# An eleventh ring slot for streamed expert weights, and the experts' first bias and gelu moved behind the transposition

**Profile.** The page is one execution under the profiler, slowest core; times in us unless marked ns, Lnnn a source line. Parts: engine busy times, 40 slices in busy tenths (PEclk is TensorE's granted clock), DMA queues, the critical chain, the costliest instruction groups (busy, mean ns, idle before and its releaser), DMA issues.

```text
span 429.2 us, 7096 instructions; the slowest of 8 cores (420.2 to 429.2 us)
## 1 busy us (share of the span) xinstructions
PE 326.2 (76%) x2876; PEld 257.3 (60%) x2876; DVE 177.2 (41%) x353; ACT 121.7 (28%) x302; POOL 86.0 (20%) x143
## 2 busy tenths in 40 slices
PE   7773666666889878878865675566695898889997
PEld 7763555665778545455542344333483698589996
DVE  0464999699967211010000000000169635816101
ACT  2659369546501210101000000000133002334330
POOL 2830365356710000000000000001065201200000
PEclk9998589869899999999988988889598899999999
DMA  7979995954979899999999999999999500000000
GB/s 195 251 270 204 298 324 183 223 143 141 303 242 297 261 300 337 339 344 337 343 337 340 332 343 335 338 344 322 220 228 235 139 2 2 0 2 2 0 2 14
DMA packets 18732, 95.20 MB, mean 222 GB/s; under 512 B 4100, under 2 KB 5483, under 8 KB 10636
## 3 DMA queue, kind: packets, MB, share of 16 engines
q1 hardware_dynamic: 18700, 94.75, 72.9%
HBM read 94.54 MB, written 0.20 MB: 221 GB/s over the span
## 4 chain that ended last, share of the span: by engine, by line
DMA 37%; PE 31%; DVE 18%; SPq 5%; issue 5%; ACT 3%; DVEq 0%; ACTq 0%
PE ps L1520 29%; DMA arena<-in_e_w 26%; DMA arena<-bc_rows 6%; DMA bc_rows<-arena 3%; DVE arena L1255 3%; DMA arena<-in_e_b 2%; SPq L584 2%; DVE arena L1247 2%; SPq L571 2%; SPq L577 1%; ACT ps L963 1%; DVE arena L1218 1%; PE ps L1528 1%; ACT arena L853 1%; DVE arena L559 1%
## 5 line engine op out<-in xcount | busy, mean ns | idle before, releaser
L1520 PE MATMUL ps<-arena 128*32 128x192 f32 (+12 forms) x2072 | 199.0, 391 | 57.7 <-DMA arena<-in_e_w 20.3
L1520 PEld LDWEIGHTS ps<-arena 128*32 128x32 f32 (+10 forms) x2072 | 143.2, 136 | 100.0 <-issue 79.0
L1356 DVE COPY arena<-ps 128x384 f32<-128x384 f32 x32 | 16.3, 552 | 139.1 <-PE ps L1756 139.1
L853 ACT ACTIVATE arena<-ps 128x384 f32<-128x384 f32 (+9 forms) x56 | 22.7, 444 | 173.9 <-PE ps L1520 151.0
L1520 PE MATMUL ps<-arena,ident 128*128 128x196 f32 (+1 forms) x204 | 51.7, 412 | 25.4 <-POOL arena L757 19.6
L1520 PEld LDWEIGHTS ps<-arena,ident 128*128 128x128 f32 (+1 forms) x204 | 42.3, 229 | 32.4 <-POOL arena L757 22.6
L1520 PE MATMUL ps<-ident 128*128 128x128 f32 x448 | 60.1, 289 | 1.6 <-POOL ident L701 1.6
L1520 PEld LDWEIGHTS ps<-ident 128*128 128x128 f32 x448 | 56.7, 202 | 5.7 <-issue 3.9
L757 POOL TENSOR_TENSOR arena<-arena 128x784 f32<-128x784 f32 x22 | 41.2, 1873 | 51.4 <-DVE arena L1255 51.4
L1255 DVE TENSOR_TENSOR_SCAN arena<-ps,arena 128x784 f32<-128x784 f32 x24 | 42.5, 1776 | 0.0
L963 ACT ACTIVATE ps<-arena 128x192 f32<-128x192 f32 x96 | 34.9, 413 | 20.2 <-DVE arena L1255 20.2
(11 more groups left out here) (203 smaller groups left out, 189.8 us busy)
## 6 DMA issues: line engine op xcount, KB each, us to landing
arena<-in_e_w SPq DMA_DIRECT2D x63, 1152.0 KB, 27.7
arena<-bc_rows SPq DMA_DIRECT2D x16, 392.0 KB, 10.8
arena<-in_mlp_w SPq DMA_DIRECT2D x10, 576.0 KB, 15.3
arena<-in_e_w SPq DMA_DIRECT2D x2, 576.0 KB, 36.1
arena<-in_patches SPq DMA_DIRECT2D x2, 294.0 KB, 5.0
arena<-in_tok_w SPq DMA_DIRECT2D x2, 288.0 KB, 4.4
arena<-in_fwd_w_in SPq DMA_DIRECT2D x1, 576.0 KB
arena<-in_bwd_w_in SPq DMA_DIRECT2D x1, 576.0 KB
```

The lines of the kernel that those rows point to most:

```text
L853: act.activation(dst, src, func, **kw).then_inc(s.taken["act"], 1)
L1356: dve.tensor_copy(hidT[:, 3 * odd:3 * odd + 3, :].rearrange("p k n -> p (k n)"), place(s_hT, i, 128, 384)).then_inc(s_hT.taken["dve"], 1)
L1520: return pe.matmul(dst, lhsT, rhs, start=start, stop=stop)
```

**Timings so far.**

- time, median of 3 runs (lowest to highest): 427.27 us (427.04 to 430.41)
- the profiled execution: its time, and the span of its slowest core: 430.88 us, 429.2 us (cores 420.2 to 429.2)
- PE busy: 326.2 us (76%)
- DVE, ACT, POOL busy: 177.2, 121.7, 86.0 us
- DMA moved: 95.20 MB, mean 222 GB/s
- chain that ended last, by engine: DMA 37%, PE 31%, DVE 18%, SPq 5%, issue 5%
- of it, DMA arena<-in_e_w (expert weights): 26%
- of it, DMA arena<-bc_rows and bc_rows<-arena: 6% and 3%
- SyncE waits for PE before issuing w1 (L577) and w2 (L584): 54.7 and 25.4 us
- three groups of experts in a row: VectorE's copy in the chain starts at: 146.56, 153.53, 160.51 us
- POOL MEMSET of 128x192 (L770), mean of one: 258 ns

**Reference program.**

```
def _L0_ffn_ref(x, phi, scale, w1, b1, w2, b2):      # N = 64 experts, D = 192, H = 768
    xn = _l2norm(x, axis=2)
    phin = scale * _l2norm(phi, axis=0)
    logits = jnp.einsum('bmd,dnp->bmnp', xn, phin)
    d = jax.nn.softmax(logits, axis=1)
    c = jax.nn.softmax(logits.reshape(b_, m_, n_ * p_), axis=-1).reshape(b_, m_, n_, p_)
    xs = jnp.einsum('bmd,bmnp->bnpd', xn, d)
    h = jax.nn.gelu(jnp.einsum('bnpd,ndh->bnph', xs, w1) + b1[None, :, None, :], approximate=False)
    ys = jnp.einsum('bnph,nhd->bnpd', h, w2) + b2[None, :, None, :]
    return jnp.einsum('bnpd,bmnp->bmd', ys, c)
...
h = _L0_tok_ref(x, L0_tok_W)
h = h + _L0_attn_ref(_layernorm(h), ...)             # Mamba, both directions
h = h + _L0_ffn_ref(_layernorm(h), ...)              # the 64 experts
h = h + _L1_attn_ref(_layernorm(h), ...)             # bi-WKV
h = h + _L1_ffn_ref(_layernorm(h), ...)              # attention, MLP, 4 experts
```

**Patch.** The ring has 11 slots in place of 10, and five of them (EARLY_SLOTS) lie ahead of the Mamba block's buffers. The room comes from a smaller scratch area of the software descriptors, from tables of the bias that are gone, and from buffers laid over each other. The loads into slots over the Mamba block are issued one by one, each after the work that frees just that half slot. Of the state rows of the first direction all B rows are read first, and then the C rows; in the second direction they are mixed. The second direction's store no longer has to land before the pair after it is issued.

The first bias is not split any more (three loads of 192 KB become one of 192 KB, already transposed; b1_cast and b1_rest and eight bias matmuls per group are gone). The hidden rows are taken out without gelu, one half by ScalarE, the other by VectorE; after the transposition VectorE adds the bias for the images' own columns alone, and ScalarE applies gelu to these. The columns of others in hidT stay zero from one memset, which GpSimd does once xs has been taken out, ahead of its memsets of xs_own. The regions of the later weights move to slots 0 to 3.

```diff
-RING = 10
-EARLY_SLOTS = 4
+RING = 11
+EARLY_SLOTS = 5
+DGE_SCRATCH = 1024
...
-            for k in range(PARTS):
-                load("b1", b1_all[PAIRS * k:PAIRS * (k + 1)], a["e_b1"])
...
             load("wout", b2_all, a["e_b2"])
+            load("b1", b1T.rearrange("p g o m q -> p (g o m q)"), a["e_b1"])
...
                 sp.dma_start(bc_rows[s], proj[s][32:64]).then_inc(rows_stored, 16)
+                if s > 0:
+                    pair_load(EARLY_SLOTS - 1)
                 sp.wait_ge(rows_stored, 16 * (s + 1))
-                if s > 0:
-                    s_xp.wait_filled(sp, 1)
-                    pair_load(EARLY_SLOTS)
-                for p in range(QUADS):
+                order = ((0, 0), (1, 0), (2, 0), (3, 0), (0, 1), (1, 1), (2, 1), (3, 1)) if s == 0 else \
+                    ((0, 0), (1, 0), (0, 1), (2, 0), (1, 1), (3, 0), (2, 1), (3, 1))
+                for p, is_c in order:
...
             w2_load(1)
-            for p in range(2, EARLY_SLOTS):
+            for p in range(2, EARLY_SLOTS - 1):
                 pair_load(p)
             state_rows(1)
+            pair_load(EARLY_SLOTS)
+            w1_load(EARLY_SLOTS + 1)
+            s_z.wait_filled(sp, 2 * DC - 1)
+            w2_load(EARLY_SLOTS + 1)
+            w1_load(EARLY_SLOTS + 2)
+            sp.wait_ge(du_ready, 4)
+            sp.wait_ge(dA_ready, UNITS)
+            sp.wait_ge(summed, UNITS + 1)
+            w2_load(EARLY_SLOTS + 2)
+            w1_load(EARLY_SLOTS + 3)
             sp.wait_ge(z_ready, 2 * DC)
-            sp.wait_ge(du_ready, 4)
-            pair_load(EARLY_SLOTS + 1)
-            sp.wait_ge(dA_ready, UNITS)
-            sp.wait_ge(summed, UNITS)
-            pair_load(EARLY_SLOTS + 2)
-            sp.wait_ge(summed, ALL_UNITS - QUADS)
-            sp.wait_ge(times_b, ALL_UNITS - QUADS + 1)
-            sp.wait_ge(b1_split, PARTS)
-            pair_load(EARLY_SLOTS + 3)
-            s_out.wait_filled(sp, 0)
-            for p in range(EARLY_SLOTS + 4, RING):
-                pair_load(p)
-            for g in range(RING // 2, NG):
-                for p in (2 * g, 2 * g + 1):
-                    w1_load(p)
+            sp.wait_ge(times_b, ALL_UNITS - 3)
+            sp.wait_ge(times_c, ALL_UNITS - 3)
+            w2_load(EARLY_SLOTS + 3)
+            sp.wait_ge(times_b, ALL_UNITS - 1)
+            sp.wait_ge(times_c, ALL_UNITS - 2)
+            w1_load(EARLY_SLOTS + 4)
+            sp.wait_ge(times_b, ALL_UNITS)
+            sp.wait_ge(last_times_c, DVE_UNITS)
+            w2_load(EARLY_SLOTS + 4)
+            sp.wait_ge(summed, ALL_UNITS)
+            pair_load(EARLY_SLOTS + 5)
+            w1_load(RING)
+            w1_load(RING + 1)
+            w2_load(RING)
+            for g in range((RING + 1) // 2, NG):
+                if 2 * g > RING + 1:
+                    w1_load(2 * g)
+                w1_load(2 * g + 1)
                 for p in (2 * g, 2 * g + 1):
                     w2_load(p)
...
             s_out.wait_filled(pool, 0)
+            for k in range(2):
+                s_xs.wait_taken(pool, k)
+            pool.memset(hidT, 0.0).then_inc(hid_zeroed, 1)
             for g in range(2):
                 own.step(pool.memset(xs_own[:, g].rearrange("p a j i -> p (a j i)"), 0.0))
-            for k in range(2):
-                s_xs.wait_taken(pool, k)
...
+            act.wait_ge(hid_zeroed, 1)
             for g in range(NG):
                 if g >= 1:
-                    s_hT.wait_filled(act, 2 * g - 1)
+                    s_hT.wait_filled(act, 2 * g - 2)
+                copy_out(s_h1, 2 * g, hid_e[:, 0:HID // 2], bank(s_h1.at[2 * g], 128, 0, HID // 2))
+                if g >= 1:
+                    act.wait_ge(expert_done, g)
                 for odd in range(2):
-                    i = 2 * g + odd
-                    copy_out(s_h1, i, hid_e[:, odd * HID // 2:(odd + 1) * HID // 2],
-                             bank(s_h1.at[i], 128, 0, HID // 2), ACT.Gelu)
+                    s_hT.wait_taken(act, 2 * g + odd)
+                    act.activation(hid_own[:, 12 * odd:12 * odd + 12, :], pre[:, odd], ACT.Gelu).then_inc(hid_ready, 1)
...
+            dve.wait_ge(loaded["b1"], 16)
             for g in range(NG):
+                s_h1.wait_filled(dve, 2 * g + 1)
+                dve.tensor_copy(hid_e[:, HID // 2:HID], bank(s_h1.at[2 * g + 1], 128, 0, HID // 2))\
+                    .then_inc(s_h1.taken["dve"], 1)
+                if g >= 1:
+                    dve.wait_ge(hid_ready, 2 * g)
+                at = IMAGES * (g % HALF_GROUPS)
                 for odd in range(2):
                     i = 2 * g + odd
                     s_hT.wait_filled(dve, i)
-                    dve.wait_ge(expert_done, g)
-                    dve.tensor_copy(hidT[:, 3 * odd:3 * odd + 3, :].rearrange("p k n -> p (k n)"),
-                                    place(s_hT, i, 128, 384)).then_inc(s_hT.taken["dve"], 1)
+                    v = bank(s_hT.at[i], 128, 0, 384).rearrange("p (m q c) -> p m q c", m=3, q=4)[:, :, :, at:at + IMAGES]
+                    TT(pre[:, odd].rearrange("p (m q) i -> p m q i", m=3), v,
+                       b1T[:, g, odd].unsqueeze(3).broadcast_to([128, 3, 4, IMAGES]), ALU.add)\
+                        .then_inc(s_hT.taken["dve"], 1)
...
-                for odd in range(2):
-                    for p, n, dst in places(odd):
-                        mm(dst, pick_pair[:, p, :], b1_parts[:, HID * odd + n.start:HID * odd + n.stop], True, False)
...
-                s_hT.wait_taken(pe, 2 * g + 1)
+                pe.wait_ge(hid_ready, 2 * g + 2)
```

More of the change, by code:

```diff
@@ L45 @@
 PAIR_W = 3 * HID
-RING = 10
-EARLY_SLOTS = 4
+RING = 11
+EARLY_SLOTS = 5
+DGE_SCRATCH = 1024
 HALF_GROUPS = NG // 2
-PARTS = 3
+BLOCKS = 2 * HC * 2
 HEADS, HD = 12, 16
@@ L70 @@
 AT_Z_PE, AT_Z, AT_ZS = ((0, 3, 7), (8, 10, 11)), ((3, 5, 8), (11, 12, 13)), ((5, 8, 10), (13, 15, 15))
-AT_OUT_PE, AT_CAST, AT_OUT_NEXT = 12, 17, (17, 19)
+AT_OUT_PE, AT_OUT_NEXT = 12, (17, 19)
 WARM_START, WARM_TOKENS, WARM_TURNED, WARM_MOE, WARM_DISPATCH, WARM_EXPERTS, WARM_GROUP = 8, 14, 2, 32, 6, 3, 5
@@ L135, in build_tower @@
         h = sb("h", [TILE, NT, D])
-        xh = sb("xh", [TILE, NT, D])
+        xh_all = sb("xh", [128, NT, D])
+        xh = xh_all[0:TILE]
         ident = sb("ident", [128, 128])
@@ L144, in build_tower @@
         nmean = sb("nmean", [TILE, NT])
-        ARENA = 52200
+        ARENA = 56088
         arena = sb("arena", [128, ARENA])
@@ L180, in build_tower @@
         ring_end = RING * SLOT_W
-        K_at = ARENA - 2500
+        K_at = ARENA - 1552
         K = Region(K_at)
@@ L192, in build_tower @@
         own_image = K.take(128, [IMAGES])
-        part_sign = K.take(PARTS * PAIRS, [PARTS - 1])
-        part_row = K.take(PARTS * PAIRS, [PAIRS])
         pick_rows = K.take(NE, [2, 128])
[L196 to L203, removed]
+        b1T = K.take(128, [NG, 2, 3, 4])
@@ L205, in both @@
+        R = Region(EARLY_SLOTS * SLOT_W + SLOT_W // 2, K_at)
         def both(parts, shape):
             return [R.take(parts, shape) for _ in range(2)]
-        tap_diag, xc, w_x = both(128, [DC * TAPS, 128]), both(128, [DC, IMAGES, PAD]), both(128, [DC, 64])
-        half_b = both(128, [DC])
-        assert R.at >= (EARLY_SLOTS + 1) * SLOT_W
-        relu_t, e_t, g_t, tanh_t = (R.take(128, [DC, T]) for _ in range(4))
-        w_dt, proj, xhT = both(RANK, [DI]), both(64, [T]), R.take(CH, [2, T])
@@ L213, in build_tower, with ends_by @@
-        w_in = both(CH, [2, 2 * DI])
-        assert R.at >= (EARLY_SLOTS + 2) * SLOT_W
+        def ends_by(slots):
+            assert R.at <= slots * SLOT_W, (R.at, slots * SLOT_W)
+        tap_diag, xc = both(128, [DC * TAPS, 128]), both(128, [DC, IMAGES, PAD])
+        w_x = [R.take(128, [DC, 64])]
+        ends_by(EARLY_SLOTS + 1.5)
+        w_in, w_dt, xhT = both(CH, [2, 2 * DI]), both(RANK, [DI]), R.take(CH, [2, T])
+        w_x.append(R.take(128, [DC, 64]))
+        half_b = both(128, [DC])
@@ L215, in build_tower @@
+        proj = [R.take(64, [T])]
+        ends_by(EARLY_SLOTS + 2.5)
+        proj.append(R.take(64, [T]))
+        relu_t, e_t, g_t = (R.take(128, [DC, T]) for _ in range(3))
         SET_W = 3 * T + 128
         sets = [R.take(128, [DC, SET_W])]
-        assert R.at >= (EARLY_SLOTS + 3) * SLOT_W
+        ends_by(EARLY_SLOTS + 3.5)
         zs, w_out = [R.take(128, [DC, T])], [R.take(128, [DC, D])]
-        b1_all = R.take(PARTS * PAIRS, [2 * HID])
-        b_rows = [R.take(128, [QUAD, T])]
+        tanh_t = R.take(128, [DC, T])
@@ new lines, in build_tower @@
+        P = Region(R.at)
+        b_rows, c_rows = [], []
+        for _ in range(2):
+            b_rows.append(R.take(128, [QUAD, T]))
+            c_rows.append(R.take(128, [QUAD, T]))
+        b_rows += [R.take(128, [QUAD, T]) for _ in range(2, QUADS)]
+        assert R.at >= (EARLY_SLOTS + 4.5) * SLOT_W
+        c_rows += [R.take(128, [QUAD, T]) for _ in range(2, QUADS)]
```

(74 more changed lines are left out.)

**Predicted.** The prediction took the weight stream, saturated at 340 GB/s from about 150 us, as the bound. Its terms, -6.9 us (slot) and about -3.5 us (experts' start), summed to -10.4 us: 417.0 us, range 412 to 422 us.

**Effect.** The edit saved 2.6% of the run time.

The changed kernel took 417.93 us in the median, against 427.87 us for the old one beside it: the ratio is 0.974, with a 95% interval of 0.970 to 0.979. So 2.1 to 2.6% are gained, 9 to 11 us. The forecast was 417.0 us. A few executions ran in a slower state of the chip; the ratios leave them out, so that a difference of ratios can be a little smaller than the difference of the medians beside it.

The account below looks back on a forecast made before the run.

Parts of the forecast that it names:

- the eleventh slot: Weight ring during the experts: one pair of 2.36 MB leaves the saturated stretch at 340 GB/s, -6.9 us.
- the tail: Stretch behind the last weights' landing, at 306 us in the old kernel: claimed to stay untouched.
- the queue had room for one more pair: Queue ahead of the experts: share 0.22 from 90 to 100 us, a hole that the finer waits fill.
- The earlier start of the experts: Chain ahead of the experts: shorter by about 3.5 us in sum, the second term of the forecast.
- The bias split leaves the chain: Start of the kernel: without bias load and split, the first state rows go out some 4 us earlier.
- The rows' order in the first direction: State rows before the Mamba scans: no gain counted; C rows behind all B rows named only as a possible delay.
- the strongest way to the other side: Mamba scans: pair 4 and C rows behind B rows delay them 10 us and more, about 432 us; slower: chance 0.02.
- The second split and the earlier fourth pair: Backward direction of the Mamba block: the second split and earlier issue of pair 4 give perhaps 1.5 us more.
- GpSimd's memsets behind xs: Ahead of the experts: the memsets, now behind xs, take back about 1.5 to 2 us.
- the experts' extra hops: Each expert group: addition, then gelu, add a microsecond or less to 7 us, hidden below 13.9 us.
- The sum of 10.4 us: Whole kernel: -6.9 us for the slot and about -3.5 us for the experts' start, near 417 us.

**Why the prediction was right, and the steps that missed.**

**The main cause is the eleventh slot.** With all of the change in place but only ten pairs allowed in flight, the kernel took 429.1 us where the old kernel took 431.6 us on the same chip: the gain fell from 2.1 to 2.6% to 0.6%, and the difference, 6.4 to 8.4 us of the 9 to 11 us, is the slot. The forecast had priced it at 6.9 us: one pair of 2.36 MB at 340 GB/s, taken out of the stretch in which the queue is never idle. The last weights land at 292.1 us in the slowest profiled core, and at 306.0 us before; from there to the end it is 123.5 and 123.2 us, so the tail was untouched, as was said.

**That the queue had room for one more pair** held, with more to spare than was used. It has no idle time left from 90 to 100 us (share 1.01, before 0.22), and it idles from 130 to 140 us instead. How little of the filled hole was needed was seen by holding five loads back some 12 us: that cost 0.6 to 2.6 us, which the scatter of the measurement nearly covers. With all loads from the sixth pair on held back by some 30 us, the kernel lost 14 to 16 us. So the hole was needed as room for the slot, and its filling paid nothing by itself beyond that.

**The earlier start of the experts** was forecast at 3.5 us. The first reload comes 4.9 us earlier in the mean of the eight cores (137.0 and 141.8 us, rounded). It is made up of 4.8 us up to the second direction's store, 1.4 us from there to the product of the last state unit, and 1.4 us given back behind it. All figures here are means of the eight cores, where nothing else is said.

- *The bias split leaves the chain, about 4 us.* The first store of the state rows does go out 4.5 us earlier (24.8 and 29.3 us), but the first rows are read only 2.4 us earlier (29.2 and 31.6 us). With the loads and the split put back alone, the kernel took 2.9 to 4.9 us more, and the first reload came 3.1 us later than in a kernel on the same chip without them, 4.9 us later than in the changed kernel on another. The term is right in kind and near in size.
- *The rows' order in the first direction, put at nothing and named only as a danger.* This is the step that failed. With the B rows read ahead of all C rows, VectorE's second product starts at 38.1 us on the slowest core; with the old order, and the fourth pair in its old place, it starts at 41.2 us, the second store goes out 2.3 us later (54.0 and 51.7 us), the first reload comes 3.0 us later and the kernel takes 2.6 us more. The first rows are read at the same time in both, 29.5 us, so 2.3 of the 3.0 us belong to the order in the first direction. The delay of the scans by 10 us and more, named as the strongest way to the other side, did not come: the order gains.
- *The second split and the earlier fourth pair, about 1.5 us in the backward direction.* From the second store to the product of the last state unit it is 61.1 us, before 62.5 us, so 1.4 us are gained. The old place of the fourth pair and the old order of the second direction together account for at most the remaining 0.7 of the 3.0 us; what the second split gives by itself was not measured.
- *GpSimd's memsets behind xs, 1.5 to 2 us back.* They stand in the chain now (0.76 us for hidT, 0.40 us for the two of xs_own). From the product of the last state unit to the first reload it is 22.8 us on all cores of the old kernel, and 23.8 us on six of the changed one, the slowest among them (114.8 to 138.6). On the other two it is 25.1 and 25.5 us: there the last 32 matmuls ahead of the reload take 3.6 and 3.9 us in place of 2.3 us. The granted clock of that stretch is 0.61 and 0.57 on these two cores, so that TensorE stood at the lower of its two levels (1.2 GHz) for most of it; on the slowest core it is 1.00 (2.4 GHz). Just ahead of it TensorE waits for GpSimd's memsets on all the cores (from 132 to 133 us it does nothing at all on the second of the two), and no run tells why the clock fell on two of them alone. So 1.0 us is lost on most cores and 1.4 us in the mean.

Undone singly, the split costs 3.8 us at the product of the last state unit (118.0 us, and 114.3 us in a kernel on the same chip that leaves it alone), and the rows' order and the fourth pair cost 3.0 us. Together that is 6.8 us, and the change gained 6.2 us (119.0 and 112.8 us). They add up within the scatter between profiles, as the same early part gave 112.8, 112.9 and 114.3 us in three of them.

The store that is ready earlier does not land as much earlier. On the slowest core of the changed kernel it goes out at 24.5 us and lands 5.7 us later; before, it went out at 28.6 us and landed in 2.7 us, so the first reads moved by 1.0 us on these two cores (30.3 and 31.3 us). Windows of the changed kernel show that the queue was still full when the store was issued and ran down behind it (DMA share and GB/s are the last two columns):

```profile
24.00:27.00 3.00, 3.00 (x17) 2.54 (x17) 0.37 (x2) 1.84 (x4) 0.00 (x0) 1.00 0.92 323
27.00:30.00 3.00, 3.00 (x20) 3.00 (x19) 1.22 (x4) 2.89 (x8) 0.00 (x0) 1.00 0.21 81
```

The Trainium skill's page "DMA: Bandwidth & Descriptors", section "Queues, rings and completion order", says that each DMA engine consumes its descriptors in ring order; the store that waits behind the weights, 24.5 KB for 5.7 us, agrees with that.

**A smaller step that missed** is the cost of the experts' extra hops, "a microsecond or less" for each group. A group became shorter, 6.44 us where it was 6.97 us. This is one turn of the old kernel's chain:

```profile
151.94 0.49 ACT arena L853
152.48 0.56 PE ps L1756 x3
153.10 0.44 issue
153.53 0.56 DVE arena L1356
154.23 4.69 PE ps L1520 x88
```

and one of the changed kernel's:

```profile
154.60 0.49 ACT arena L855
155.14 0.56 PE ps L1744 x3
156.09 0.45 ACT arena L1003 x2
156.68 4.36 PE ps L1512 x80
```

From the end of TensorE's long run to the start of the next it is 2.1 us, before 2.3 us: an addition (0.22 us) and the gelu of four columns (0.45 us for the two) stand in place of a copy out of PSUM (0.56 us) and an issue of 0.44 us. Eight bias matmuls are gone, and TensorE's run falls from 4.69 to 4.36 us. The sign was wrong. No run tested this part alone; by the traces it can hardly move the end, as the queue needs 13.9 us for each group.

The sum of 10.4 us lies inside the measured 9 to 11 us, and that it fits so closely is in part luck. The first reload moved by 4.9 us and not 3.5 us, and with the 6.4 to 8.4 us of the slot that would be 11 to 13 us. The two profiles do lie that far apart (13.4 us in the mean of the cores: 4.9 us up to the first reload and 8.6 us behind it, 283.9 and 275.3 us), the medians do not, and what makes up the difference is open.

**What to carry to other kernels.**

Where a stream of weights saturates the queue to its end, read two times from the trace: when the ring is full, and when its first slot is given back. If the first lies well ahead of the second, one more slot is worth one slot's transfer, and a fuller queue ahead of that is worth next to nothing by itself. Faster experts behind the first release should be worth nothing either, but no run here tested that alone. The idle time of the queue ahead of the first release gives an estimate of how many more slots would pay; here it was some 9 us, which is room for about one more pair of 6.9 us. That was not tried.

A small store that later reads depend on lands only when the weights queued in front of it are through: making it ready 4.5 us earlier brought the first reads forward by 2.4 us in the mean of the cores, and by 1.0 us on the slowest ones. Small transfers that different engines wait for are best read in the order in which the binding engine wants them: here that was worth some 2 us.

**What the runs showed of the hardware that was not expected.**

While the queue is backed up, issuing itself becomes slow on SyncE: the timeline of the changed kernel has

```profile
138.64 0.80 SPq L580 DMA_DIRECT2D arena<-in_e_w  x2
...
172.66 7.84 SPq L580 DMA_DIRECT2D arena<-in_e_w  x2
180.54 6.29 SPq L587 DMA_DIRECT2D arena<-in_e_w  x2
...
242.94 6.38 SPq L580 DMA_DIRECT2D arena<-in_e_w  x2
```

that is 0.4 us for each issue into an empty queue, and 3.5 us for each of the 22 issues from 172.66 to 249.32 us (76.2 us in all). It is the time in which the stream moves one such load (1.18 MB at 340 GB/s, 3.5 us). In this kernel SyncE does nothing but issue transfers; what such issues would cost an engine that also computes, no run here shows.
